# Attention and a routed feed-forward: the last batch dispatched in two halves, masks behind the heads, another order at the start

### What is the reference?

```python
h = layernorm(x)
q, k, v = h @ w_q.T, h @ w_k.T, h @ w_v.T
score = where(causal, q @ k.T * 16 ** -0.5, -inf)       # per head
x = x + layernorm((softmax(score) @ v) @ w_o.T)
inp = layernorm(x)
xn = w_norm * inp * rsqrt(mean(inp * inp) + 1e-6)
w, sel = top_k(softmax(xn @ w_router), 4)
buf[e, pos] = xn[token]            # pos: how many earlier entries chose expert e; dropped from 128 on
y[e] = (silu(buf[e] @ w_gate[e]) * (buf[e] @ w_up[e])) @ w_down[e]
out[token] += w * y[e, pos]
shared = sigmoid(xn @ w_shared_gate) * ((silu(xn @ sw_gate) * (xn @ sw_up)) @ sw_down)
x = x + layernorm(inp + out + shared)
```

### What was edited?

1. The last batch is routed in two halves of two tiles: logits, softmax, top four, places in the experts' buffers and the scatters. The place counts become two jobs ("pos", 0) and ("pos", 1), with 6 filling matmuls before each instead of 10 before the one. VectorE does the gating of the shared expert's first two chunks between steps of the second half.
2. The expert stage uses the pairs of banks in another order (rows 1, hidden 2, turned 3, outputs 0). It waits for the drains of the last gate/up chunks, and only its first output product waits for that of the shared output.
3. In the maxima, all heads' matmuls come first, and the masks' behind them.
4. At the start, `zero_b` is the first memset, and TensorE multiplies zeros 14 times before the constants are there, and 5 times behind the first transposes. VectorE instead of GpSimd subtracts for the low part of the projection weights.
5. The raw shared weights are loaded to `probs[0]`, no longer where queries and keys are drained to. They are split later: high and low parts of half 0 behind the first two projections, of half 1 inside the first batch.

```diff
-    return [("gu", 0), ("pos",)] + [("gu", c) for c in range(1, SC)] + [("down",)]
+    return [("gu", 0), ("pos", 0), ("gu", 1), ("gu", 2), ("gu", 3), ("pos", 1), ("gu", 4), ("gu", 5), ("down",)]
...
+ROWS, HIDDEN, TURNED, OUTPUTS = 1, 2, 3, 0
...
-        swgu_raw = probs[1][:, S * 2:S * 2 + KH * 2 * FS].rearrange("p (k f) -> p k f", k=KH)
+        swgu_raw = probs[0][:, 0:KH * 2 * FS].rearrange("p (k f) -> p k f", k=KH)
...
 GpSimd
+            nc.gpsimd.memset(zero_b[:, :], 0.0).then_inc(pool_init, 1)
             nc.gpsimd.memset(qs[:, :, :, :].bitcast(f32), 0.0).then_inc(pool_init, 1)
...
-            pool.wait_ge(wqkv_loaded, 16)
-            for k in range(KH):
-                pool.wait_ge(wqkv_high, k + 1)
-                nc.gpsimd.tensor_tensor(wqkv_sb[1][:, k, :], wqkv_raw[:, k, :], wqkv_sb[0][:, k, :], ALU.subtract).then_inc(wqkv_ready, 1)
...
-            pool.wait_ge(slot_ready, B)
-            for t in range(TB):
-                dispatch(t)
+            for half in range(2):
+                pool.wait_ge(slot_ready, B + half)
+                for t in (2 * half, 2 * half + 1):
+                    dispatch(t)
...
 TensorE
+            def idle_zeros(z, n):
+                for _ in range(n):
+                    mm(z[:, S:2 * S], zero_b[:, :], zero_b[:, None, :].to_broadcast([P, S // P, P]), start=True, stop=True)
+
+            pe.wait_ge(pool_init, 1)
+            idle_zeros(ps[3], 14)
             pe.wait_ge(const_loaded, 16)
...
-                    idle_work(ps_of(ph, "pos"), 10)
+                    idle_work(ps_of(ph, *name), 6)
...
+                    for n, hh in enumerate(heads):
+                        mm(z[:, n * stride:n * stride + keys], QT[:, 2 * c + hh // 2, t * P:t * P + P],
+                           KT[hh % 2][:, 2 * c + hh // 2, 0:keys], start=n % both == 0, stop=False)
                     for first in range(0, len(heads), both):
-                        for n in range(first, first + both):
-                            hh = heads[n]
-                            mm(z[:, n * stride:n * stride + keys], QT[:, 2 * c + hh // 2, t * P:t * P + P],
-                               KT[hh % 2][:, 2 * c + hh // 2, 0:keys], start=n == first, stop=False)
                         last = mm(diagonal[:, first:first + both, :], ident_b[:, :], tri_b[:, None, :].to_broadcast([P, both, P]),
                                   start=False, stop=True)
...
             for i in range(2):
                 transposed(ph, 0, i)
+            idle_zeros(ps[3], 5)
...
             gate_up(ph, 0)
-            positions(ph, B)
-            for c in range(1, SC):
+            positions(ph, B, (0, TB // 2), ("pos", 0))
+            for c in range(1, 4):
+                gate_up(ph, c)
+            positions(ph, B + 1, (TB // 2, TB), ("pos", 1))
+            for c in range(4, SC):
                 gate_up(ph, c)
             down(ph)
...
-            for s in range(SLOTS):
-                pe.wait_ge(drained[s], ALL_ROUNDS + FREE)
-            idle_work(ps[3], 8)
+            for c in (3, 4, 5):
+                wait_drained(pe, ph, "gu", c)
+            wait_drained(pe, ph, "pos", 1)
+            idle_work(ps[TURNED], 8)
...
 ScalarE
             for i in range(2):
                 transposed(Phase("start"), i)
-            act_e.wait_ge(split_loaded, 32)
-            for k in range(KH):
-                go(swgu_sb[0][:, k, :], swgu_raw[:, k, :], ACT.Copy).then_inc(swgu_high, 1)
-            act_e.wait_ge(const_ready, 5)
             for t in range(2):
                 qkv(Phase("start"), 0, t)
+            act_e.wait_ge(split_loaded, 32)
+            shared_high(0)
...
                     qkv(ph, b, t)
+                    if not shared and t == 2:
+                        shared_high(1)
...
 VectorE
             first_norm(0)
+            for k in range(KH):
+                dve.wait_ge(wqkv_high, k + 1)
+                v.tensor_tensor(wqkv_sb[1][:, k, :], wqkv_raw[:, k, :], wqkv_sb[0][:, k, :], ALU.subtract).then_inc(wqkv_ready, 1)
+            for i in range(2):
+                transposed_low(Phase("start"), 0, i)
             dve.wait_ge(const_loaded, 16)
...
-            routing(B, link)
-            places(ph, B, link)
-            for c in range(SC):
+            routing(B, link, (0, 2), behind_exp=second_logits)
+            wait_drained(dve, Phase("end"), "router", 1)
+            places(ph, B, link, (0, 2), ("pos", 0))
+            routing(B + 1, link, (2, 4), behind_top=lambda: gated(ph, B, 0))
+            gated(ph, B, 1)
+            places(ph, B, link, (2, 4), ("pos", 1))
+            for c in range(2, SC):
                 gated(ph, B, c)
             add_shared(ph, B)
```

More of the change, by code:

```diff
@@ L103, in shared_jobs, with numbered @@
 def shared_jobs():
-    return [("gu", 0), ("pos",)] + [("gu", c) for c in range(1, SC)] + [("down",)]
-def numbered(names):
-    assert len(names) % SLOTS == 0, len(names)
-    return {n: j for j, n in enumerate(names)}, len(names) // SLOTS
+    return [("gu", 0), ("pos", 0), ("gu", 1), ("gu", 2), ("gu", 3), ("pos", 1), ("gu", 4), ("gu", 5), ("down",)]
+def numbered(names, whole=True):
+    assert len(names) % SLOTS == 0 or not whole, len(names)
+    return {n: j for j, n in enumerate(names)}, -(-len(names) // SLOTS)
 START_JOBS, START_ROUNDS = numbered(ahead_jobs())
@@ L155 @@
 LINKS_START, LINKS_BATCH, LINKS_SHARED = 16, 56, 16
+LINKS_LAST = 27
 def sandwich_kernel(nc, x, wqkv, wo, wn, wr, swgu, swd, wgu, wd, consts, out):
@@ L532, in _ @@
             pool.wait_ge(rows_moved, B)
-            pool.wait_ge(slot_ready, B)
-            nc.gpsimd.memset(eact[:, :, :, FH:FHP], 0.0).then_inc(pool_init, 1)
-            for t in range(TB):
-                dispatch(t)
+            for half in range(2):
+                pool.wait_ge(slot_ready, B + half)
+                if half == 0:
+                    nc.gpsimd.memset(eact[:, :, :, FH:FHP], 0.0).then_inc(pool_init, 1)
+                for t in (2 * half, 2 * half + 1):
+                    dispatch(t)
             pool.wait_ge(base_stored, B * 16 + FREE)
@@ L582, in gate_up, with positions @@
                 last.then_inc(filled[ph.slot("gu", c)], 1)
-            def positions(ph, n):
-                wait_free(pe, ph, "pos")
+            def positions(ph, n, tiles=(0, TB), name=("pos",)):
+                wait_free(pe, ph, *name)
                 if ph.jobs is LAST_JOBS:
-                    idle_work(ps_of(ph, "pos"), 10)
+                    idle_work(ps_of(ph, *name), 6)
                 pe.wait_ge(mask_ready, n)
[L590 to L593, removed]
+                lo, hi = tiles
+                z = ps_of(ph, *name)[:, 0:(hi - lo) * E]
+                mm(z, before_b[:, :], mask[:, lo:hi, :].rearrange("p t e -> p (t e)"), start=True, stop=False)
+                mm(z, ones_b[:, :], before[:, lo:hi, :].rearrange("p t e -> p (t e)"),
+                   start=False, stop=True).then_inc(filled[ph.slot(*name)], 1)
             def down(ph):
@@ L765, in batch @@
                     pe.wait_ge(late_loaded, 48)
+                    pe.wait_ge(const_ready, 5)
                 if ahead:
@@ L837, in rows_transposed @@
                 for k in range(KH):
-                    last = tr(bank(0, r % 2)[:, k * P:k * P + P], xe[:, r, k * P:k * P + P], ident)
+                    last = tr(bank(ROWS, r % 2)[:, k * P:k * P + P], xe[:, r, k * P:k * P + P], ident)
                 last.then_inc(xt_full, 1)
@@ L844, in hidden @@
                 for k in range(KH):
-                    last = mm(bank(1, r % 2)[:, 0:2 * F], xeT[:, r % 2, k, :], wgu_sb[e % NW][:, k, :], start=k == 0, stop=k == KH - 1)
+                    last = mm(bank(HIDDEN, r % 2)[:, 0:2 * F], xeT[:, r % 2, k, :], wgu_sb[e % NW][:, k, :], start=k == 0, stop=k == KH - 1)
                 last.then_inc(gu_full, 1)
@@ L850, in hidden_transposed @@
                 for k in range(2):
-                    last = tr(bank(2, r % 2)[0:FHP, k * P:k * P + P], eact[:, r % 2, k, :], ident)
+                    last = tr(bank(TURNED, r % 2)[0:FHP, k * P:k * P + P], eact[:, r % 2, k, :], ident)
                 last.then_inc(at_full, 1)
             def outputs(e, r):
+                if e == 0:
+                    wait_drained(pe, ph, "down")
                 pe.wait_ge(at_drained, e + (1 + FREE))
@@ L858, in outputs @@
                 for k in range(2):
-                    last = mm(bank(3, r % 2)[:, 0:H], eactT[:, r % 2, k, :], wd_sb[e % NW][:, k, :], start=k == 0, stop=k == 1)
+                    last = mm(bank(OUTPUTS, r % 2)[:, 0:H], eactT[:, r % 2, k, :], wd_sb[e % NW][:, k, :], start=k == 0, stop=k == 1)
                 last.then_inc(d_full, 1)
-            for s in range(SLOTS):
-                pe.wait_ge(drained[s], ALL_ROUNDS + FREE)
-            idle_work(ps[3], 8)
+            for c in (3, 4, 5):
+                wait_drained(pe, ph, "gu", c)
+            wait_drained(pe, ph, "pos", 1)
+            idle_work(ps[TURNED], 8)
             for e in range(3):
@@ L888, in _ @@
```

(95 more changed lines are left out.)

32 lines of the change are left out of this document (17 added, 15 removed).

### What does the profiler show before the change?

One profiled execution on the slowest core, in us unless ns is written; L12 is line 12 of the kernel. 1 busy time (PEld: TensorE's weight loads), 2 busy tenths in 40 slices (PEclk: granted clock), 3 DMA queues, 4 the chain that ended last, 5 costly groups with the idle time before them and its releaser, 6 DMA issues.

```text
span 561.5 us, 9142 instructions
## 1 busy us (share of the span) xinstructions
PE 513.6 (91%) x3048; PEld 376.5 (67%) x3048; DVE 351.6 (63%) x1066; ACT 265.0 (47%) x493; POOL 195.0 (35%) x283
## 2 busy tenths in 40 slices
PE   1999988899998999999899999999999899999983
PEld 0866647597666888766688876678677566776531
DVE  6587745758769674876967488566651344444137
ACT  2555762265774335577432557752321444444114
POOL 6112330210433741042274103247137155664502
PEclk9999999999999999999999999999899999999988
DMA  8991000000000210000021060077320499877684
GB/s 283 362 375 39 2 0 1 2 0 1 1 2 11 100 70 0 0 0 0 7 72 58 1 243 16 1 211 231 112 77 17 132 292 306 167 136 197 88 267 150
DMA packets 42980, 56.57 MB, mean 101 GB/s; under 512 B 4391, under 2 KB 33997, under 8 KB 42816
## 3 DMA queue, kind: packets, MB, share of 16 engines
q1 hardware_dynamic: 35264, 47.59, 26.1%
q0 software_dynamic: 7680, 8.53, 8.2%
HBM read 34.34 MB, written 26.35 MB: 108 GB/s over the span
## 4 chain that ended last, share of the span: by engine, by line
PE 53%; DVE 14%; DMA 8%; issue 4%; ACT 3%; DVEq 0%; POOL 0%; ACTq 0%; POOLq 0%; SPq 0%
PE ps L580 10%; PE ps L624 5%; PE ps L650 5%; PE ps L845 4%; PE ps L602 4%; PE ps L664 3%; DMA acc_dram<-V,tok 3%; PE ps L675 3%; PE ps L859 3%; DMA acc_dram<-act_sb,tok 2%; PE ps L775 2%; DVE stats L1150 2%; PE ps L703 2%; PE ps L626 2%; DMA OT<-slots_dram 2%
## 5 line engine op out<-in xcount | busy, mean ns | idle before, releaser
L1286 DVE TENSOR_REDUCE mx<-ps 128x4 f32<-128x1024 f32 (+2 forms) x96 | 95.6, 1041 | 23.3 <-PE ps L626 22.7
L512 POOL TENSOR_SCALAR_AFFINE_SELECT probs<-probs 128x256 f32<-128x256 f32 x128 | 50.7, 408 | 144.0 <-ACT probs L985 129.5
L490 POOL DMA_INDIRECT slots_dram<-xn,slot x64 | 63.1, 987 | 37.4 <-issue 37.4
L985 ACT ACTIVATE probs<-ps 128x896 f32<-128x896 f32 x64 | 57.6, 918 | 13.6 <-PE ps L650 11.4
L624 PE MATMUL ps<-KTe,QT 128*128 128x256 f32 (+3 forms) x128 | 46.3, 369 | 0.6 <-ACT KTo L960 0.6
L624 PE MATMUL ps<-KTo,QT 128*128 128x256 f32 (+3 forms) x128 | 45.8, 364 | 0.0
L626 PE MATMUL ps<-tri_b,ident_b 128*128 128x128 bf16 (+2 forms) x176 | 44.7, 254 | 0.0
L845 PE MATMUL ps<-weights,act_sb 128*128 128x352 f32 x128 | 43.2, 460 | 0.2 <-ACT act_sb L1075 0.2
L664 PE MATMUL ps<-probs,V 128*32 128x128 f32 (+3 forms) x512 | 38.6, 436 | 1.3 <-POOL probs L512 1.3
L580 PE MATMUL ps<-xnT_high,swgu_high 128*128 128x512 f32 x88 | 39.1, 444 | 0.2
L913 ACT ACTIVATE probs<-ps 128x512 f32<-128x512 f32 x20 | 12.0, 598 | 55.0 <-PE ps L580 54.9
(11 more groups left out here) (186 smaller groups left out, 1149.3 us busy)
## 6 DMA issues: line engine op xcount, KB each, us to landing
weights<-in_wgu SPq DMA_DIRECT2D x32, 352.0 KB, 5.6
slots_dram<-probs SPq DMA_DIRECT2D x1, 4352.0 KB, 21.2
acc_dram<-act_sb SPq DMA_DIRECT2D x2, 2176.0 KB, 21.7
OT<-slots_dram SPq DMA_DIRECT2D x32, 136.0 KB, 3.7
weights<-acc_dram SPq DMA_DIRECT2D x8, 512.0 KB, 8.3
weights<-in_wd SPq DMA_DIRECT2D x20, 192.0 KB, 5.5
probs<-in_wd SPq DMA_DIRECT2D x12, 192.0 KB, 4.9
acc_dram<-probs SPq DMA_DIRECT2D x4, 512.0 KB, 3.1
```

Source lines behind the costliest of these rows:

```text
L490: nc.gpsimd.indirect_dma_start(slots_dram, bass.IndirectOffsetOnAxis(ap=slot[:, t, k:k + 1].bitcast(u32), axis=0), xn[:, t, :], None, boun ...
L512: last = nc.gpsimd.affine_select(out=v, in_=v, compare_op=ALU.is_ge, fill=nothing, base=0, pattern=[[0, 2], [1, P]], channel_multiplier=-1)
L985: o = go(pA[c % 2][:, heads[0], :], z[:, 0:896], ACT.Exp)
L1286: v.tensor_reduce(mx[:, t, 4 * c + heads[0]:4 * c + heads[0] + n], z, AX, ALU.max).then_inc(drained[ph.slot("max", c, i)], 1)
```

### What were the times without the change?

| | |
|---|---|
| median of 3 runs | 561.86 us (560.38 to 562.85) |
| profiled execution | 563.26 us, span 561.5 us |
| TensorE (PE) busy | 513.6 us, 91% |
| VectorE (DVE) busy | 351.6 us, 63% |
| ScalarE (ACT) busy | 265.0 us, 47% |
| GpSimd (POOL) busy | 195.0 us, 35% |
| chain that ended last | PE 53%, DVE 14%, DMA 8%, issue 4%, ACT 3% |
| mean granted TensorE clock | 0.98 of full speed |

### Faster or slower?

The kernel now needs 0.85% less time.

The kernel after takes 554.90 us (median of 9, 552.42 to 559.93) against 561.86 us before (median of 9, 558.48 to 562.85); the ratio is 0.9915, with an interval of 0.9886 to 0.9945. Its profiled execution took 553.11 us with a span of 551.3 us, at a mean granted clock of 0.987.

What follows compares the result with a forecast made beforehand. TensorE, busy 91% of the span, was taken to set the pace nearly everywhere. 561.9 - 3 - 3 - 1.5 = 554.4, plus half a microsecond for friction: predicted 554.9 us, range 551 to 559.2.

Steps and rivals of the forecast that it cites:

- the start: Start of the kernel: projections of tiles 0 and 1 take some 4.5 us instead of 6.85 and start 1 us earlier; 3 us gained.
- the masks: Maxima: masks behind all heads save one weight-load change in each of about 80 groups, 0.04 us of TensorE each; 3 us gained.
- the last batch: Last batch: halves and six fillers bring first slots about 1.5 us earlier, and the experts pass it on; 1.5 us gained.
- half a microsecond of friction: Whole kernel: half a microsecond added to the summed time of 554.4 us.
- The friction at the start: Start: the shared weights' split, moved between the projections, eats some of the gain, leaving 3 us; no size of its own.
- VectorE slowed by GpSimd: Start: VectorE's four normalisations take 4.42 us because GpSimd's subtractions run beside them; VectorE would subtract in about 1.8 us.
- The wait for the shared output's drain: Last batch, before the experts: TensorE no longer waits for this drain; counted within the 1.5 us gained.

### Why was the prediction right?

It said 554.9 us, within 551 to 559.2, from three gains of 3 us (the start), 3 us (the masks) and 1.5 us (the last batch) with half a microsecond of friction taken off, and 554.90 us was measured, a ratio of 0.9915 (0.9886 to 0.9945). The main cause is not one part: three small gains on TensorE's path add up, by the traces. The masks behind the heads, alone in the kernel before, gave a ratio of 0.9955 (561 to 558 us) and are the largest part that the timed runs show by itself. Halving the last batch brings its first scatter 1.53 us nearer to its router (a batch's router is here the moment its first transposed tile is drained for routing), and the end with it. The start's order, without the zeros, has the first turned queries 1.6 to 2.3 us earlier; no run has this order alone, so what it brings at the end is not timed, and an unchanged start varied by 0.6 us between two traces. Together that is 5.6 to 6.3 us, beside 7.0 by the medians and 4.8 by the ratio. A higher clock is not the cause: the changed kernel's averaged 0.981, the old one's 0.987.

*The start, 3 us expected.* The mechanism was there: the first turned queries came at 21.70 instead of 25.55 us. The normalisations took 1.38 instead of 4.42 us, the projections began 1.34 us earlier, and with TensorE at its fast pace they took 8.5 instead of 11.05 us. The step that failed is that this arrives at the end undiminished. With the zeros alone in the kernel before, the queries were 2.58 us earlier and the kernel 560.58 against 561.09 us, ratio 0.9999 (0.9977 to 1.0022), at a mean granted clock of 0.978 instead of 0.986. In the traced execution 1.6 us of the lead went in one more fall of the clock, behind the first router; that falls ate the rest in the timed ones is argued from the mean clock. Without the zeros the changed kernel took 553.9 us in one run and 556.0 in another, and with them 554.9 and 554.2.

*The friction at the start.* The prediction let the moved split of the shared weights eat some of the gain. It ate 0.16 us: with the split ahead of the drains again, the first negated maxima came at 40.57 instead of 40.73 us.

*VectorE slowed by GpSimd.* The prediction put VectorE's long normalisations down to GpSimd's subtractions beside them, and that is right for that trace, 3 us of VectorE. With the subtractions back on GpSimd they began at 10.01 us, when the normalisations (8.98, 1.38 us) were nearly over, and the queries came 0.66 us later: the collision hangs on the landing of a load. The old kernel with the zeros alone had no collision either, as GpSimd began at 10.74 us there. What the move brings in any case is the shorter subtraction, 1.82 us on VectorE against 3.6 to 3.8 on GpSimd. The Trainium skill, page "SBUF — State Buffer", section "SBUF: two separate sides", says that VectorE, in some of its instructions, and GpSimd take a common pair of ports by an exclusive lock for a whole instruction, so that one blocks the other. The trace agrees, 4.42 us for four instructions beside GpSimd and 1.38 us for the same four without.

*The masks, 3 us expected.* This term, 0.04 us in each of 80 groups, was a little too large and its reason only half right. A group of two heads takes 0.78 instead of 0.86 us, and the weight load's idle time stood at fewer places but was not shorter in sum (3.4 us at 20 places before, 3.5 us at 16 after, in windows of equal length). A full batch from router to router is 0.5 us shorter (99.1 to 98.6 us with a fall of the clock in each), so three of them and the first make about 2 us, 0.025 us for each of 80 groups; the kernel with the masks alone gained 2.5 us. The groups of four heads with 256 keys, 4 of the 20 in a batch, gain nothing (0.76 us in both kernels), and the other 16 at 0.08 us would make 1.3 us. Why only 0.5 us of it arrives is not shown. Between the first router and the second, where neither profiled execution has a fall, the changed kernel is only 0.24 us faster (97.27 to 97.03), the old kernel with the masks alone 0.55 (96.72).

*The last batch, 1.5 us expected.* Right in size and in path: first scatter 16.59 instead of 18.12 us behind the router, and the scatters of both halves follow one another without a gap (19.29 us in both), so the second half's slots came in time. The first expert starts 4.36 us behind the last scatter with the new waits and 4.35 with the old: its rows' load was the limit in both, but TensorE was ready at the same moment. The wait for the shared output's drain, which the prediction has TensorE drop, therefore cost nothing in the kernel before and would have cost the gain in the kernel after, where that drain ends at 428.67 us and the first expert begins at 428.45; with the old wait it would begin at about 430.4, by an estimate from these rows. The experts pass the gain on: 9.98 us of lead at their start, 10.2 at the end in the two profiled executions.

*What the prediction did not see.* Falls of the clock. In the two profiled executions those behind the second and third router made 3.2 us of the 10 us between them, and the executions of the changed kernel spread over 7.5 us. The thought that the masks' order prevents them fell: with the masks alone in the kernel before, it fell behind two of three routers all the same.

### What carries over to other kernels?

Don't price a change by the difference of two traces when the clock falls in one of them and not in the other: find marks that both have, and compare only stretches with the same falls. Work that is put in to have TensorE fast early needs a timed run, not only an earlier mark in the trace; here 2.6 us at the start of the old kernel were worth nothing in its time. Where a long row of equal issues stands between two stages (sixteen scatters of 1.29 us), halve what stands ahead of it and start the row sooner. Then see which engine comes next: here TensorE had no time to spare behind the row, and a wait of 1.92 us that had cost nothing had to go as well.

### What was not expected of the hardware?

With TensorE busy in nearly every slice, the granted clock falls from 2.4 to 1.2 GHz behind a stretch of 24 matmuls of 34 columns, for 3.4 us at a cost of 1.6 us, in some executions and not in others of the same instructions. Of the two executions profiled of the kernel without zeros, one has it behind the second router and the other nowhere behind the first three. Behind the last router all eleven traces have one, of 3.4, 6.8 or 10.2 us. The Trainium skill, page "TensorE: Matmul & The Clock Gate", Part 1, says that the point at which the clock rises under sustained matmuls varies from run to run. In these traces it is the fall that varies, in whether it comes and how long it lasts.

At the start the profile grants 1.00 throughout (0 to 20 us before), while four matmuls of 512 columns take 2.05 us at 14.50 and 1.09 us at 21.35: there the distance between starts shows the pace, the clock column does not.

Zeros multiplied in the first 12 us lowered the mean clock of whole executions of the old kernel from 0.986 to 0.978. It is so in every kernel timed: the six with zeros average 0.978 to 0.983, the three without 0.985 to 0.990. In the trace of the old kernel with zeros, part of that is a fall during the start itself (10 to 12 us) and part one behind the first router, 100 us later. Why the zeros should bear on that one stays open.
